# Layer 1's LayerNorm statistics in two halves of the TensorE array, with mean and root spread by ScalarE

## What was changed

For `i >= 4` the `OM` weights are 64 columns wide. The mean goes to partitions 0 to 63 and the mean of squares to partitions 64 to 127 of the same bank; their matmuls alternate. ScalarE squares the 64 rows of the mean into the upper half of a buffer, and copies the mean twice, to the lower and the upper half of an SBUF tile, from which VectorE subtracts it. The logarithm is taken of 64 rows, the exponential twice, once for each half of the root's tile. The semaphore `sSTM`, raised after the mean's matmuls, is not raised for these strips; no instruction of layer 1 waits for it.

```diff
@@ stats
+        if i >= 4:
+            for g in range(NCH):
+                e.matmul(c.PS[0:64, 512 * bm:512 * bm + W], c.OM[:, 0:64], hs(c, s, g, 1),
+                         start=(g == 0), stop=(g == NCH - 1))
+                mm = e.matmul(c.PS[64:128, 512 * bm:512 * bm + W], c.OM[:, 0:64], ys(c, s, g, 1),
+                              start=(g == 0), stop=(g == NCH - 1))
+            mm.then_inc(c.sST, 1)
+            return
@@ ln_b
-        e.activation(out=a, in_=bank(c, ln_banks(i)[0]), func=AF.Square).then_inc(c.sLA, 1)
+        o = 512 * ln_banks(i)[0]
+        e.activation(out=a[64:128, :], in_=c.PS[0:64, o:o + W], func=AF.Square)
+        mean = ln_small(c, i, 2)
+        e.copy(out=mean[0:64, :], in_=c.PS[0:64, o:o + W])
+        e.copy(out=mean[64:128, :], in_=c.PS[0:64, o:o + W]).then_inc(c.sLA, 1)
         e.wait_ge(c.sLD, ld(i, 1))
-        e.activation(out=a, in_=a, func=AF.Ln, bias=con(c, c.KEPS)).then_inc(c.sLA, 1)
+        e.activation(out=a[64:128, :], in_=a[64:128, :], func=AF.Ln, bias=con(c, c.KEPS)[64:128, :]
+                     ).then_inc(c.sLA, 1)
         e.wait_ge(c.sLA, la(i, 2))
-        e.activation(out=rs, in_=a, func=AF.Exp, scale=-0.5).then_inc(c.sLA, 1)
+        e.activation(out=rs[0:64, :], in_=a[64:128, :], func=AF.Exp, scale=-0.5)
+        e.activation(out=rs[64:128, :], in_=a[64:128, :], func=AF.Exp, scale=-0.5).then_inc(c.sLA, 1)
@@ d1
+        if i >= 4:
+            o = 512 * ln_banks(i)[0]
+            e.tensor_tensor(out=a[64:128, :], in0=c.PS[64:128, o:o + W], in1=a[64:128, :], op=ALU.subtract
+                            ).then_inc(c.sLD, 1)
+            return
@@ ln1_t
         e.tensor_tensor(out=three(c.TT[:, o:o + 1024], 2), in0=three(xs(c, i % 4, 2 * k, 2), 2),
-                        in1=over(bank(c, ln_banks(i)[0]), 2), op=ALU.subtract).then_inc(c.sLD, 1)
+                        in1=over(ln_small(c, i, 2), 2), op=ALU.subtract).then_inc(c.sLD, 1)
```

More of the change, by code:

```diff
@@ L1120, in d1 @@
         e.wait_ge(c.sLA, la(i, 1))
-        e.tensor_tensor(out=a, in0=bank(c, ln_banks(i)[1]), in1=a, op=ALU.subtract
-                        ).then_inc(c.sD1 if i < 4 else c.sLD, 1)
+        if i >= 4:
[3 more added lines that the diff above has]
+            return
+        e.tensor_tensor(out=a, in0=bank(c, ln_banks(i)[1]), in1=a, op=ALU.subtract).then_inc(c.sD1, 1)
     def split():
```

## The computation

```python
def _layernorm(x, axis=-1, eps=1e-5):
    m = jnp.mean(x, axis=axis, keepdims=True)
    v = jnp.var(x, axis=axis, keepdims=True)
    return (x - m) / jnp.sqrt(v + eps)
...
    # x: (8, 2048, 1024)
    xn = _layernorm(x, axis=-1)
    x = x + _L0_attn_ref(xn, ...) + _L0_ffn_ref(xn, ...)
    xn = _layernorm(x, axis=-1)                              # the change is here
    x = x + _L1_attn_ref(xn, ...) + _L1_ffn_ref(xn, ...)
```

## Where the time went without the edit

| what | value |
|---|---|
| time, median of 3 runs (lowest to highest) | 1421.42 us (1417.72 to 1421.64) |
| the profiled execution: time, span of its slowest core (core 5) | 1421.33 us, 1419.7 us |
| spans of the 8 cores | 1408.5 to 1419.7 us |
| busy over the span: TensorE, VectorE, ScalarE | 97%, 46%, 42% |
| chain that ended last: TensorE, DMA, VectorE, ScalarE | 88%, 4%, 3%, 2% |
| busy from 470 to 580 us: TensorE, VectorE, ScalarE | 109.74, 76.43, 40.61 of 110 us |

### Profiler output for the unedited kernel

How to read it: one execution, slowest core, us unless ns; L and a number is a source line. 1 busy time by engine, 2 the same in 40 slices (tenths; PEclk the granted TensorE clock), 3 DMA queues, 4 the chain that set the end, 5 groups by cost and what they waited for, 6 DMA issues and landing times.

```text
span 1419.7 us, 22305 instructions; the slowest of 8 cores (1408.5 to 1419.7 us)
## 1 busy us (share of the span) xinstructions
PE 1372.9 (97%) x8096; PEld 565.5 (40%) x8096; DVE 651.5 (46%) x1009; ACT 600.7 (42%) x669; POOL 146.0 (10%) x240
## 2 busy tenths in 40 slices
PE   4998899999999999999999999999999999989999
PEld 1343344444444444444433333333333333323333
DVE  7888522531552696232667225542244411343214
ACT  5675032032023233333256555545555455444451
POOL 0000000000000003540122001220012200112000
PEclk8999999999999999999999999999999999999999
DMA  9413996674742537750577227972178721687412
GB/s 263 157 60 70 244 273 143 176 185 109 226 134 52 171 101 227 252 193 1 105 106 110 54 90 145 154 106 58 53 158 156 107 64 45 149 186 105 76 51 75
DMA packets 64490, 184.09 MB, mean 130 GB/s; under 512 B 7408, under 2 KB 7536, under 8 KB 60800
## 3 DMA queue, kind: packets, MB, share of 16 engines
q0 software_dynamic: 29792, 73.41, 29.6%
q1 hardware_dynamic: 34592, 109.24, 25.0%
HBM read 214.08 MB, written 20.97 MB: 166 GB/s over the span
## 4 chain that ended last, share of the span: by engine, by line
PE 88%; DMA 4%; DVE 3%; issue 2%; ACT 2%; SPq 0%; DVEq 0%; ACTq 0%; POOLq 0%
PE PS L817 18%; PE PS L802 16%; PE PS L674 14%; PE PS L702 13%; PE PS L772 8%; PE PS L853 5%; PE PS L834 5%; PE PS L766 4%; PE PS L862 2%; DMA XO<-x1sp 2%; PE PS L619 1%; DMA AR<-wvo 1%; DMA SC<-fc1s 1%; PE PS L622 1%; DMA X<-x 1%
## 5 line engine op out<-in xcount | busy, mean ns | idle before, releaser
L1079 ACT ACTIVATE PT<-PS,NBP 128x2048 bf16<-128x2048 f32 x96 | 188.8, 1967 | 190.4 <-PE PS L834 190.4
L674 PE MATMUL PS<-H,W1B 128*128 128x512 bf16 x1024 | 234.1, 385 | 18.3 <-ACT H L957 8.1
L802 PE MATMUL PS<-Y,BR 128*128 128x512 fp8e4 x1024 | 234.2, 380 | 0.0
L702 PE MATMUL PS<-Y,W2B 128*128 128x512 bf16 x1024 | 222.8, 379 | 0.7 <-DVE X L1237 0.7
L963 ACT ACTIVATE Y<-PS,CO 128x512 bf16<-128x512 f32 x128 | 87.0, 686 | 273.2 <-PE PS L674 273.2
L674 PEld LDWEIGHTS PS<-H,W1B 128*128 128x128 bf16 x1024 | 99.8, 99 | 144.8 <-issue 32.9
L702 PEld LDWEIGHTS PS<-Y,W2B 128*128 128x128 bf16 x1024 | 99.8, 98 | 121.5 <-issue 1.8
L802 PEld LDWEIGHTS PS<-Y,BR 128*128 128x128 fp8e4 x1024 | 94.2, 98 | 130.5 <-issue 26.9
L1403 DVE TENSOR_SCALAR Y<-PS,CO 128x512 fp8e4<-128x512 f32 x128 | 95.5, 749 | 106.9 <-PE PS L817 106.6
L1085 ACT ACTIVATE PT<-PS,NBP 128x1024 bf16<-128x1024 f32 (+3 forms) x128 | 94.5, 789 | 113.0 <-PE PS L834 112.9
L1237 DVE SCALAR_TENSOR_TENSOR X<-PS,X 128x512 f32<-128x512 f32 x128 | 87.9, 689 | 107.1 <-PE PS L702 107.1
(11 more groups left out here) (115 smaller groups left out, 1221.4 us busy)
## 6 DMA issues: line engine op xcount, KB each, us to landing
WR<-wa POOLq DMA_DIRECT2D x80, 256.0 KB, 4.8
WX<-wa POOLq DMA_DIRECT2D x80, 256.0 KB, 5.0
ZI<-w2l POOLq DMA_DIRECT2D x16, 1024.0 KB, 7.5
BR<-w SPq DMA_DIRECT2D x32, 512.0 KB, 3.4
x1sp<-X SPq DMA_DIRECT2D x4, 2048.0 KB, 6.5
XO<-x1sp SPq DMA_DIRECT2D x32, 256.0 KB, 6.3
out<-XO SPq DMA_DIRECT2D x32, 256.0 KB, 5.6
TI<-fc1q SPq DMA_DIRECT2D x12, 512.0 KB, 8.1
```

The source lines that it names most:

```text
L674: mm = e.matmul(bank(c, i % 4), c.W1B[:, 1024 * g + 128 * fo:1024 * g + 128 * (fo + 1)], hs(c, s, g, 1), start=(g == 0), stop=(g == NCH - 1))
L702: mm = e.matmul(bank(c, i % 4), c.W2B[:, 1024 * g + 128 * d:1024 * g + 128 * (d + 1)], ys(c, s, g, 1), start=(g == 0), stop=(g == NCH - 1))
L802: mm = e.matmul(pb, c.BR[:, 4096 * (b % 2) + 128 * g:4096 * (b % 2) + 128 * (g + 1)], c.Y1[:, W * g:W * (g + 1)], start=(g == 0), stop=(g ...
L1079: e.activation(out=c.PT[:, 2048 * (t % 2):2048 * (t % 2 + 1)], in_=c.PS[:, 0:2048], func=AF.Exp, scale=0.125, bias=c.NBP[:, p:p + 1]).then ...
```

## Measured

New time over old: 0.9964, so close to no change.

The changed kernel took 1416.16 us (median), the kernel before, run beside it, 1420.9 us: a ratio of 0.9964 with a 95% interval of 0.9953 to 0.9976. By that ratio it is 5.1 us less (0.0036 x 1420.9), between 3.4 and 6.7 us; the two medians differ by 4.7 us. Some executions of any of these kernels fall into a slower state, in which cores show a lower granted clock: one of the changed kernel's seven did (1528.31 us), and while the median counts it, the ratio and all that follows leave such executions out. The prediction was 1415.8 us.

A forecast was written before the change was run, and what follows sets the result against it. TensorE was taken to bound 470 to 580 us, with VectorE limiting the gain: 6.0 us saved less 0.4 us of waiting, net 5.6 us, gave 1415.8 us, between 1411.5 and 1420.0.

The forecast's parts named there:

- The price of a pair: A strip's statistics on TensorE: eight pairs take 1.9 to 2.0 us instead of 3.46, saving about 1.5 us, 6.0 for four.
- What VectorE gives back: Strips 2 and 3: VectorE closes gaps of 1.13 and 0.95 us, squares come late, TensorE waits some 0.4 us more.
- the last strip: Fourth strip's statistics: TensorE has 1.5 us in hand and loses nothing.
- ScalarE: Three more operations of about 0.60 us, 1.8 us a strip, two ahead of the variance; VectorE reaches it after the copies end.
- the V evictions: Last strip, behind the copies on ScalarE: they keep over 1 us in hand.
- Later stages: Stages after the change: bound by TensorE, they should pass the gain on.
- The strongest way to slower: Pairs not side by side save nothing; two copies, 1.2 us a strip, hold VectorE's queue: about 1424 us; slower 0.07.
- faster by over 0.3%: Whole kernel's time: chance 0.60, against 0.33 for within 0.3% and 0.07 for slower.

## Afterwards

### Why the prediction was right

The main cause of the measured 5.1 us (3.4 to 6.7) is that matmuls in the two halves of the array run at the same time. A strip's sixteen matmuls held TensorE for 3.46 us at full width and hold it for 1.85 us as eight pairs. With both sums put into the same half, so that none can pair, and all else of the change kept, they took 3.57 us, and the kernel was level with the one before (ratio 1.0005, 0.9992 to 1.0017). Over the stretch that holds all of the change, from the squares of the first strip, strip 0, to the first norm matmul behind the projections (85.7 us before, 80.2 us after), pairing is worth 6.6 us: the stretch took 86.8 us without it.

Point by point:

- **The price of a pair.** The prediction took it from eight 64-column matmuls elsewhere in the kernel that already ran in twos, and said 1.9 to 2.0 us for a strip's sums and 1.5 us saved. Measured: 1.85 us, and about 0.1 us more ahead of them, where the array changes from full width to halves: the eleven tiles of the feed-forward matmul ahead of the first sums take 19.08 us from their start to the first sum, against 19.00 us before. Saved: 3.46 - 1.95 = 1.5 us. The Trainium skill, TensorEngine Tiling (Array Packing), section Key Properties, says that changing the tiling mode drains TensorE; the trace agrees in kind, with 0.4 us in which no weights are loaded at either end of the halves' matmuls (0.12 us is usual between two loads there), of which only about 0.1 us at an end shows in the matmuls.
- **What VectorE gives back.** The prediction said that VectorE, all but full among the tiles of strips 2 and 3, would close its gaps, deliver strip 2 late for squaring and let TensorE wait 0.4 us more at that strip's sums. Gaps of 1.13 and 0.95 us did close, and TensorE's wait for the squares went from 0.26 to 0.90 us: 0.64 us more, so the mechanism was right and the size short by 0.24 us. The prediction left out that the variance costs VectorE more than before. It now starts at partition 64, between operations that start at 0: from the start of the multiplication ahead of it to its own, and from there to the next addition, VectorE took 1.24 and 0.73 us where 1.13 and 0.60 us had been. With the variance taken over all 128 partitions and all else of the change kept, these were 1.13 and 0.60 us again and TensorE waited 0.65 us, 0.39 us more than before: the 0.4 us of the prediction. At the last strip TensorE was said to lose nothing, and it does not wait there. The Trainium skill, VectorE: DVE Perf Modes, section Two Vector instructions with no wait between them, states a rule by which an operation begins only when all earlier ones have ended if an input or its output starts in another group of 32 partitions than that of the last operation that read, or wrote, the same memory. This trace agrees, at 0.24 us a strip: the variance starts 1.24 us after a multiplication that lasts 1.22 us, where it had started 1.13 us after it, before its end.
- **That it is VectorE.** With two of its subtractions, 1.13 us each, moved behind the cast of strip 2, this wait fell to nothing, and 0.42 us of waiting turned up at strip 3's sums instead; the stretch was 0.4 us shorter. Work of a full engine can be moved, but here about half of the wait came back at the next strip.
- **ScalarE.** The prediction held three more operations a strip to be off the path. Two further copies, 1.1 us a strip, lengthened the stretch by only 0.3 us, from 80.2 to 80.5 us: right. In the last strip the V evictions were said to keep over 1 us in hand; the first behind the statistics ends at 531.2 us, and TensorE comes for its bank at 532.5 us.
- **Later stages.** They were said to pass the gain on. The stretch is 5.5 us shorter and the kernel 5.1 us; from the end of the stretch to the last addition to the output the cores' medians are 856.1 us before and 856.5 us after, which is within their spread.
- **The strongest way to slower** rested on pairs that do not form. Without pairs the kernel was level, not slower by the 2.6 us named (1424 against 1421.4): VectorE then has its gaps back (1.34 and 1.05 us), and the copies do not hold it up there; the stretch grew by about 1 us only. Of that, some 0.2 us a strip is the change to halves and back, and 0.26 us is that TensorE waited 0.52 us at strip 2's sums, where it had waited 0.26 us.

So the sum stands: 6.0 us less 0.4 us was predicted, 6.0 us less 0.6 us measured in the stretch. That the time itself came within 0.4 us of the forecast is partly luck, as the same kernel's times scatter from 1414.1 to 1418.9 us. The chances were less sharply met: the gain of 0.36% is on the side of "faster by over 0.3%", given 0.60, but its interval (0.24 to 0.47%) reaches across that line.

### What to carry to other kernels

Where two sums over the same partitions need few output rows, put them in two halves of the array: on an engine that bounds the stage the pair costs what one matmul did, with some 0.2 us here for each change to halves and back, and the price can be read beforehand from any narrow matmuls that the kernel already has. Then ask what the freed engine waits for next. A neighbour that fills its last gap turns a saving into a wait (here 0.64 of 6.0 us). Moving the neighbour's work took this wait away and brought 0.42 us of it back a strip later; making that work shorter, by keeping the variance on the partitions where its neighbours start, took 0.25 us off.
